# Experts of a routed MLP: inputs split as 128 and 64 rows instead of twice 96, and the next expert's transposes placed ahead of the down projection

## The chip, the cores and the metric

The kernel runs on one core of a Trainium2 chip. The core has five engines with queues of their own: TensorE (PE, matrix products; its weight loads are listed as PEld), VectorE (DVE), ScalarE (ACT), GpSimd (POOL) and SyncE (SP, which here issues transfers). The metric is the device time of one execution in microseconds (us), lower is better. Before the change it is 1702.38 us, the median of three runs (1698.48 to 1706.17).

## The reference, cut to what matters

The model has two layers over 2176 tokens of width 192. The change is in the experts of the first layer's feed-forward part, and this is what they compute: 16 experts, each of which takes the 272 tokens that score highest for it.

```python
E = 16; TOP_K = 2; F_EXP = 4 * D                    # D = 192, F_EXP = 768
capacity = math.ceil(n / E * TOP_K)                 # 272
topk_score, topk_ids = jax.lax.top_k(scores.T, capacity)
xg = x[topk_ids]                                    # (16, 272, 192)
gate = jax.nn.silu(jnp.einsum('ecd,efd->ecf', xg, Wg))
up = jnp.einsum('ecd,efd->ecf', xg, Wu)
out = jnp.einsum('ecf,edf->ecd', gate * up, Wd)
out = out * topk_score[..., None]
y = jnp.zeros((n, d), x.dtype).at[topk_ids.reshape(-1)].add(out.reshape(-1, d))
```

Everything here is fp32. What comes before it (tokens, attention, the choice of the tokens) and behind it (merging y into the stream, the second layer) is the same in both kernels.

## The kernel before, in words

The program is a row of stages. Each has its own instruction streams, one for each engine, joined by semaphores, and a stage begins when the one before is done. The order on an engine is the order in which the code writes it; no scheduler stands between. The stage of the experts, `experts_stage` (L1127), takes the 16 experts one after another.

For one expert e:

- GpSimd has gathered its 272 rows from device memory into `ex_rows`, as three pieces of 91, 91 and 90 rows (L1165). It gathers the rows of all 16 experts first, 48 gathers, and only then does its queue come to the scatters of the results (L1175).
- TensorE transposes the rows (L1228): the 192 inputs are cut into k = 0 and k = 1 of 96 each, so there are 2 x 3 transposes into `ex_p_x`, and ScalarE copies each half to `ex_xT` (L1189), 96 rows by 272 columns.
- Gate and up (L1238): the 768 units are six steps f of 128. In each, the gate is a sum of two products (k = 0, 1) into `ex_p_g`, and up a sum of two into `ex_p_u`. Each product has 96 rows of weights by 128 columns, and streams 272 columns. ScalarE takes silu of the gate (L1197), VectorE multiplies it with up into `ex_hid` (L1208). `ex_p_g` and `ex_p_u` have two buffers each, and step f waits for the product of step f - 2.
- Down (L1245): for each of the three pieces of rows, a sum of six products over the 768 units, streaming 192 columns. It waits for the last `ex_hid`. VectorE scales the result by the score into `ex_yo` (L1213), and GpSimd adds it to `y` in device memory. `ex_yo` has two buffers, and VectorE waits at the first piece of expert e until the scatter of e - 2 has landed and GpSimd says so (L1173).
- When the down products of e are done, SyncE loads the weights of expert e + 2 into the buffer that has come free (L1154 for gate and up, L1155 for down). After the last of them it loads what the next stages need (L49).

On TensorE the order of an expert is: transposes, gate and up, down. The transposes of e + 1 come behind the down products of e, so gate and up of e + 1 have to wait until ScalarE has copied them.

In the built program each product names a shape, its rows and its weight columns rounded up to 32, 64 or 128. Products of up to 32 rows or columns elsewhere in the kernel use parts of the array side by side: the heads of attention (L665) four strips of 32 rows, its sums over values (L720, L724) and the sums of the last stage (L2079) four strips of 32 columns.

A product in fp32 leaves two records in the trace, and a transpose in fp32 one.

## Time and profile before

| | us |
|---|---|
| median of three runs | 1702.38 |
| the profiled execution, its own time | 1700.49 |
| its span in the trace | 1698.7 |
| first transpose of the experts to their last down product | 574.3 to 904.7 |
| one expert, from the start of its down products to that of the next | 19.32 |

| engine | busy, share of the span |
|---|---|
| PE | 1407.0 us, 83% |
| PEld | 811.8 us, 48% |
| DVE | 780.9 us, 46% |
| ACT | 566.3 us, 33% |
| POOL | 519.1 us, 31% |

How to read it: times are from the start of the span. A record of TensorE starts where its columns begin to stream; its end is modelled and lies behind the start of the next, so what a product costs is read from start to start and not from its length. Idle time of an engine stands in brackets behind its row with what released it. The stage of the experts takes 330 of the 1699 us; the page's chain of what ended last ends in the final stage and says nothing of this one.

### The profile page before, as it was taken

The page shows a single profiled execution, that of the slowest core. Times are in us where ns is not written, and L with a number is a line of the kernel's source. Part 1 is how long each engine was busy: PE and PEld are TensorE (multiplying, and loading weights), DVE is VectorE, ACT ScalarE, POOL GpSimd, SP SyncE. Part 2 cuts the span into 40 slices and gives each one's busy share as a digit, 9 for nine tenths or more (in the row PEclk, how much of TensorE's full clock was granted, in tenths as well). Part 3 has the DMA queues.
Part 4 walks back from the last instruction along what each step waited for, and adds up shares of the span by engine and source line. Part 5 has one row for each costly group of instructions (what it writes and reads, how often), then busy time and mean ns, then how long its engine had stood idle before and what let it go on. Part 6 is the DMA issues. An engine that isn't in the chain of part 4 may idle for free. (4 is left out here: it accounts for less than half of the span.)

```text
span 1698.7 us, 25699 instructions
## 1 busy us (share of the span) xinstructions
PE 1407.0 (83%) x9667; PEld 811.8 (48%) x9667; DVE 780.9 (46%) x1934; ACT 566.3 (33%) x928; POOL 519.1 (31%) x604
## 2 busy tenths in 40 slices
PE   1988999998898786999993769856788897898897
PEld 0642677775576675778772235422232222222221
DVE  3333245555356211222121465463747567566565
ACT  0221334332220011111110110034666766657665
POOL 3610001012001665222221131233454534635343
PEclk9975589997789797999996579866999999999999
DMA  9300000000410154433461043026244353442432
GB/s 221 79 1 1 1 2 2 2 3 2 134 33 1 33 130 96 109 94 94 103 172 29 18 81 36 1 71 146 57 115 110 74 133 77 109 114 61 129 96 58
DMA packets 86254, 119.98 MB, mean 71 GB/s; under 512 B 30352, under 2 KB 76288, under 8 KB 84240
## 3 DMA queue, kind: packets, MB, share of 16 engines
q1 hardware_dynamic: 76679, 107.30, 25.8%
q0 software_dynamic: 8192, 6.98, 2.5%
q10 hardware_dynamic: 1260, 4.06, 1.0%
q8 instruction: 78, 1.28, 0.3%
q14 instruction: 45, 0.37, 0.1%
HBM read 100.33 MB, written 17.97 MB: 70 GB/s over the span
## 5 line engine op out<-in xcount | busy, mean ns | idle before, releaser
L1937 DVE TENSOR_TENSOR space<-space,st_p_w 128x448 f32<-128x448 f32 (+1 forms) x480 | 277.0, 605 | 207.2 <-PE st_p_w L2053 180.8
L1816 ACT ACTIVATE space<-st_p_h 128x896 f32<-128x896 f32 (+1 forms) x320 | 284.3, 896 | 175.7 <-PE st_p_h L2040 145.9
L1746 POOL TENSOR_TENSOR space<-space 128x448 f32<-128x448 f32 (+1 forms) x160 | 176.5, 1105 | 289.4 <-ACT space L1816 181.5
L2053 PE MATMUL st_p_w<-st_wts,sel 96*128 96x448 bf16 (+1 forms) x480 | 168.7, 360 | 46.5 <-DVE space L1937 40.6
L2040 PE MATMUL st_p_h<-st_zmov,w1mov 99*128 99x448 bf16 (+1 forms) x640 | 176.0, 357 | 22.7 <-ACT space L1816 17.8
L2079 PE MATMUL st_p_c<-space,st_w 128*32 128x448 f32 (+1 forms) x1280 | 159.1, 553 | 0.0
L2053 PEld LDWEIGHTS st_p_w<-st_wts,sel 96*128 96x128 bf16 x480 | 46.0, 97 | 226.3 <-DVE space L1937 155.9
L1175 POOL DMA_INDIRECT y<-ex_yo,index x48 | 72.3, 1506 | 198.4 <-DVEq L1216 148.1
L1245 PE MATMUL ex_p_y<-space,ex_hid 128*91 128x192 f32 (+1 forms) x576 | 99.6, 332 | 30.2 <-DVE ex_hid L1208 15.3
L1208 DVE TENSOR_TENSOR ex_hid<-ex_sg,ex_p_u 128x272 f32<-128x272 f32 x96 | 42.0, 438 | 173.6 <-ACT ex_sg L1197 173.6
L1238 PE MATMUL ex_p_g<-ex_xT,space 96*128 96x272 f32 x384 | 106.9, 402 | 8.8 <-issue 7.8
L1245 PEld LDWEIGHTS ex_p_y<-space,ex_hid 128*91 128x91 f32 (+1 forms) x576 | 91.3, 161 | 39.8 <-DVE ex_hid L1208 22.2
L1238 PE MATMUL ex_p_u<-ex_xT,space 96*128 96x272 f32 x384 | 105.3, 397 | 0.0
L2040 PEld LDWEIGHTS st_p_h<-st_zmov,w1mov 99*128 99x128 bf16 x640 | 63.0, 100 | 57.8 <-ACT space L1816 26.5
L1197 ACT ACTIVATE ex_sg<-ex_p_g 128x272 f32<-128x272 f32 x96 | 38.1, 397 | 153.6 <-PE ex_p_u L1238 153.6
L1238 PEld LDWEIGHTS ex_p_g<-ex_xT,space 96*128 96x128 f32 x384 | 72.8, 193 | 26.0 <-issue 10.2
L1238 PEld LDWEIGHTS ex_p_u<-ex_xT,space 96*128 96x128 f32 x384 | 74.2, 193 | 15.6
L516 POOL TENSOR_TENSOR at_fid<-at_fsq 68x68 f32<-68x68 f32 x32 | 10.4, 324 | 203.0 <-ACT at_fsq L548 203.0
L1213 DVE TENSOR_SCALAR ex_yo<-ex_p_y,ex_rows 91x192 f32<-91x192 f32 (+1 forms) x48 | 19.8, 414 | 102.7 <-PE ex_p_y L1245 84.2
L582 ACT ACTIVATE at_prob<-at_p_s 68x816 f32<-68x816 f32 x32 | 27.1, 846 | 113.1 <-PE at_p_s L665 113.1
L656 PE MATMUL at_p_m<-xn,const_w_qk 96*128 96x272 f32 x180 | 58.9, 455 | 0.0
L1189 ACT COPY ex_xT<-ex_p_x 96x272 f32<-96x272 f32 x32 | 10.8, 382 | 142.8 <-PE ex_p_x L1228 142.7
(302 smaller groups left out, 2252.9 us busy)
## 6 DMA issues: line engine op xcount, KB each, us to landing
space<-wf SPq DMA_DIRECT2D x128, 224.0 KB, 3.6
space<-in_we_gu SPq DMA_DIRECT2D x16, 1152.0 KB, 7.5
space<-in_we_d SPq DMA_DIRECT2D x16, 576.0 KB, 8.9
space<-wf SPq DMA_DIRECT2D x32, 192.0 KB, 3.3
wt<-st_wT SPq DMA_DIRECT2D x17, 288.0 KB, 2.8
st_wts<-wt SPq DMA_DIRECT2D x24, 168.0 KB, 3.4
w1mov<-w_parts SPq DMA_DIRECT2D x6, 512.0 KB
st_zmov<-z_parts SPq DMA_DIRECT2D x24, 112.0 KB, 4.1
```

The source lines that it names most:

```text
L656: mm = pe.matmul(p_proj[bank], w_qk[:, k, v, c, :], xn[:, k, g * SL:(g + 1) * SL], start=(k == 0), stop=(k == KD - 1))
L1175: pool.indirect_dma_start(out=dram["y"], in_=yo[e % 2][0:ST[r], r, :], in_offset=None, out_offset=bass.IndirectOffsetOnAxis(ap=index[0:ST[ ...
L1197: act.activation(sg[:, f % 2, :], p_g[f % 2][:], ACT.Silu).then_inc(s_sg, 1)
L1208: dve.tensor_tensor(hid[u][:, f, :], sg[:, f % 2, :], p_u[f % 2][:], ALU.mult).then_inc(s_hid, 1)
L1238: mm = pe.matmul(p[f % 2][:], w_gu[u][:, k, v, f * 128:(f + 1) * 128], xT[u][:, k, :], start=(k == 0), stop=(k == KD - 1))
L1245: mm = pe.matmul(p_y[r % 2][0:ST[r], :], hid[u][:, f, r * SW:r * SW + ST[r]], w_d[u][:, f, :], start=(f == 0), stop=(f == FC - 1))
L1746: pool.tensor_tensor(hw[4 * at % 8][:, 0:width(t)], g[2 * at % 3][:, 0, 0:width(t)], wb[at % 4][:, 0:width(t)], ALU.mult).then_inc(s_hwp, 1)
L1816: act.activation(g[at % 3][:, :, 0:width(t)], p_h[at % 2][:, :, 0:width(t)], ACT.Gelu_apprx_tanh).then_inc(s_g, 1)
L1937: dve.tensor_tensor(hw[at % 8][:, 0:width(t)], g[at // 2 % 3][:, m % 2, 0:width(t)], p_w[(by_dve(quad, x) - 1) % 2][:, 0:width(t)], ALU.mu ...
L2040: mm = pe.matmul(p_h[i % 2][:, y, 0:width(t)], w1mov[:, s, c * 128:(c + 1) * 128], zmov[t % 2][:, s, 0:width(t)], start=True, stop=True)
L2053: pe.matmul(p_w[k % 2][:, 0:width(t)], sel[:, c % 8, :], wts[:, 2 * s + c // 8 - HB, 0:width(t)], start=True, stop=True).then_inc(s_pw, 1)
L2079: mm = pe.matmul(p_c[32 * x:32 * x + 32, 0:width(t)], w2[:, 2 * x + hg, c, :], hw[(4 * at + x) % 8][:, 0:width(t)], start=False, stop=(q = ...
```

## The change

Three things are changed, in two functions and in the layout of the weights.

- The 192 inputs are cut as 128 and 64. The first 128 are one product of 128 rows for the gate and one for up. The other 64 stand twice in `ex_xT[:, 1]`: on rows 0 to 63 and again on rows 64 to 127. The weights of the gate for these 64 inputs lie on rows 0 to 63, those of up on rows 64 to 127 (third slice of `w_gu`). So the two short products of a step address different rows of TensorE and different tiles of its result.
- To have the 64 inputs on both halves, each piece of rows is transposed for the lower half and multiplied with the identity for the upper one: one transpose and one plain product for each piece. The semaphores are counted once for each half instead of once for each transpose.
- TensorE's transposes of expert e + 1 stand between gate and up of e and down of e; ScalarE's copies of e + 1 stand, as before, behind its six silu of e.

```diff
-        xT = [sb(st, f"ex_xT{u}", [DK, KD, CAP]) for u in range(2)]
+        xT = [sb(st, f"ex_xT{u}", [128, KD, CAP]) for u in range(2)]
...
-        p_x = [ps(st, f"ex_p_x{k}", [DK, CAP]) for k in range(2)]
+        p_x = [ps(st, f"ex_p_x{k}", [128, CAP]) for k in range(2)]
...
+            def turn(e):
+
+                pe.wait_ge(s_got[e % 2], 48 * (e // 2) + 48)
+                for k in range(KD):
+                    if e:
+                        pe.wait_ge(s_x, KD * (e - 1) + k + 1)
+                    for r in range(3):
+                        slots = slice(r * SW, r * SW + ST[r])
+                        if k == 0:
+                            mm = pe.transpose(p_x[0][:, slots], rows[0:ST[r], e, r, 0:128], ident[0:ST[r], 0:ST[r]])
+                        else:
+                            pe.transpose(p_x[1][0:64, slots], rows[0:ST[r], e, r, 128:D], ident[0:ST[r], 0:ST[r]])
+                            mm = pe.matmul(p_x[1][64:128, slots], rows[0:ST[r], e, r, 128:D],
+                                           ident[0:ST[r], 0:ST[r]], start=True, stop=True)
+                    mm.then_inc(s_xp, 1)
+
+            turn(0)
+            for e in range(E):
...
+                for f in range(FC):
+                    unit = slice(f * 128, (f + 1) * 128)
+                    pe.wait_ge(s_hid, FC * e + f + 1)
+                    for v, p in enumerate((p_g, p_u)):
+                        pe.matmul(p[f % 2][:], w_gu[u][:, v, unit], xT[u][:, 0, :], start=True, stop=False)
+                    for v, p in enumerate((p_g, p_u)):
+                        half = slice(64 * v, 64 * v + 64)
+                        mm = pe.matmul(p[f % 2][:], w_gu[u][half, 2, unit], xT[u][half, 1, :], start=False, stop=True)
+                    mm.then_inc(s_gu, 1)
+                if e + 1 < E:
+                    turn(e + 1)
+                pe.wait_ge(s_hid, FC * (e + 1) + 2)
...
-        gu, part = KD * 2 * F, KD * 2 * F + FC * D
-        w_gu = [space[0:DK, u * part:u * part + gu].rearrange("p (k v f) -> p k v f", k=KD, v=2) for u in range(2)]
+        gu, part = 3 * F, 3 * F + FC * D
+        w_gu = [space[:, u * part:u * part + gu].rearrange("p (v f) -> p v f", f=F) for u in range(2)]
...
-    pl["we_gu"] = gu.reshape(E, 2, F, KD, DK).transpose(0, 4, 3, 1, 2)
+    gu = gu.reshape(E, 2, F, D).transpose(0, 3, 1, 2)
+    pl["we_gu"] = np.concatenate([gu[:, 0:128], gu[:, 128:D].transpose(0, 2, 1, 3).reshape(E, 128, 1, F)], 2)
```

The next two pieces are TensorE's order in the program before the change. First, the start of expert 0: its transposes and the first two steps of gate and up. A row reads line, kind, result and operands, weight columns by streamed columns, and how many in a row; the number in a name is the buffer.

```order
L1228 MATMUL ex_p_x0<-const_ident,ex_rows 96x91 x2
L1228 MATMUL ex_p_x0<-const_ident,ex_rows 96x90
L1228 MATMUL ex_p_x1<-const_ident,ex_rows 96x91 x2
L1228 MATMUL ex_p_x1<-const_ident,ex_rows 96x90
L1238 MATMUL ex_p_g0<-ex_xT0,space 128x272 x2
L1238 MATMUL ex_p_u0<-ex_xT0,space 128x272 x2
L1238 MATMUL ex_p_g1<-ex_xT0,space 128x272 x2
L1238 MATMUL ex_p_u1<-ex_xT0,space 128x272 x2
```

The same place on TensorE in the changed program, from the last piece of the 64 inputs on. L1230 is the transpose for the lower half, L1231 the plain product for the upper one; L1245 are the products of 128 rows, L1248 those of 64.

```order
L1230 MATMUL ex_p_x1<-const_ident,ex_rows 64x90
L1231 MATMUL ex_p_x1<-const_ident,ex_rows 64x90
L1245 MATMUL ex_p_g0<-ex_xT0,space 128x272
L1245 MATMUL ex_p_u0<-ex_xT0,space 128x272
L1248 MATMUL ex_p_g0<-ex_xT0,space 128x272
L1248 MATMUL ex_p_u0<-ex_xT0,space 128x272
L1245 MATMUL ex_p_g1<-ex_xT0,space 128x272
L1245 MATMUL ex_p_u1<-ex_xT0,space 128x272
L1248 MATMUL ex_p_g1<-ex_xT0,space 128x272
L1248 MATMUL ex_p_u1<-ex_xT0,space 128x272
```

There are four products in a step as before, but gate and up alternate, and in each step two products over the whole array are followed by two over 64 rows.

Second, TensorE between expert 0 and expert 1 before the change.

```order
L1238 MATMUL ex_p_g1<-ex_xT0,space 128x272 x2
L1238 MATMUL ex_p_u1<-ex_xT0,space 128x272 x2
L1245 MATMUL ex_p_y0<-space,ex_hid0 91x192 x6
L1245 MATMUL ex_p_y1<-space,ex_hid0 91x192 x6
L1245 MATMUL ex_p_y0<-space,ex_hid0 90x192 x6
L1228 MATMUL ex_p_x0<-const_ident,ex_rows 96x91 x2
L1228 MATMUL ex_p_x0<-const_ident,ex_rows 96x90
L1228 MATMUL ex_p_x1<-const_ident,ex_rows 96x91 x2
L1228 MATMUL ex_p_x1<-const_ident,ex_rows 96x90
L1238 MATMUL ex_p_g0<-ex_xT1,space 128x272 x2
```

And the same place on TensorE in the changed program; L1256 are the down products.

```order
L1248 MATMUL ex_p_g1<-ex_xT0,space 128x272
L1248 MATMUL ex_p_u1<-ex_xT0,space 128x272
L1228 MATMUL ex_p_x0<-const_ident,ex_rows 128x91 x2
L1228 MATMUL ex_p_x0<-const_ident,ex_rows 128x90
L1230 MATMUL ex_p_x1<-const_ident,ex_rows 64x91
L1231 MATMUL ex_p_x1<-const_ident,ex_rows 64x91
L1230 MATMUL ex_p_x1<-const_ident,ex_rows 64x91
L1231 MATMUL ex_p_x1<-const_ident,ex_rows 64x91
L1230 MATMUL ex_p_x1<-const_ident,ex_rows 64x90
L1231 MATMUL ex_p_x1<-const_ident,ex_rows 64x90
L1256 MATMUL ex_p_y0<-space,ex_hid0 91x192 x6
L1256 MATMUL ex_p_y1<-space,ex_hid0 91x192 x6
```

The transposes have moved from behind the down products to ahead of them, they are nine instructions instead of six, and L1230 and L1231 alternate three times. Behind the down products the gate of the next expert follows at once.

## Rows read from the trace of the kernel before

**Rows 1.** The page's costliest groups: lines of the experts

```profile
L1245 PE MATMUL ex_p_y<-space,ex_hid 128*91 128x192 f32 (+1 forms) x576 | 99.6, 332 | 30.2 <-DVE ex_hid L1208 15.3
L1238 PE MATMUL ex_p_g<-ex_xT,space 96*128 96x272 f32 x384 | 106.9, 402 | 8.8 <-issue 7.8 <-ACT ex_xT L1189 1.0
```

**Rows 2.** Windows: busy us of each engine (records), granted clock, DMA share, GB/s

```profile
655.00:905.00 250.00, 230.64 (x1164) 197.38 (x1162) 49.95 (x117) 38.96 (x102) 58.68 (x39) 1.00 0.46 110
649.10:654.50 5.40, 5.05 (x18) 4.09 (x18) 0.70 (x2) 0.67 (x2) 4.41 (x3) 0.50 0.40 49
```

**Rows 3.** Timeline, one expert to the next: start, us, engine, line, [idle before]

```profile
702.58 1.08 PE L1238 MATMUL ex_p_g<-ex_xT,space 96*128 96x272 f32 x4
703.50 1.08 PE L1238 MATMUL ex_p_u<-ex_xT,space 96*128 96x272 f32 x4
705.54 6.09 PE L1245 MATMUL ex_p_y<-space,ex_hid 128*91 128x192 f32 x36 [0.96 <-DVE ex_hid L1208]
711.46 0.64 PE L1228 MATMUL ex_p_x<-const_ident,ex_rows 91*96 91x91 f32 x6
...
712.66 1.16 PE L1238 MATMUL ex_p_g<-ex_xT,space 96*128 96x272 f32 x4 [0.56 <-issue]
...
724.86 0.40 PE L1245 MATMUL ex_p_y<-space,ex_hid 128*91 128x192 f32 x1 [0.96 <-DVE ex_hid L1208]
```

**Rows 4.** Timeline around the long stall at expert 2

```profile
641.60 1.58 POOL L1175 DMA_INDIRECT y<-ex_yo,index  x1 [0.30 <-issue]
...
648.65 0.74 DVE L1213 TENSOR_SCALAR ex_yo<-ex_p_y,ex_rows 91x192 f32<-91x192 f32 x2 [18.54 <-POOLq L1173]
...
649.12 4.14 PE L1245 MATMUL ex_p_y<-space,ex_hid 128*90 128x192 f32 x12 [14.82 <-DVE ex_yo L1213]
...
654.69 1.16 PE L1238 MATMUL ex_p_g<-ex_xT,space 96*128 96x272 f32 x4 [0.52 <-issue]
```

**Rows 5.** Two transposes of 128 columns, then strips of 32 columns

```profile
522.20 0.27 PE L1104 MATMUL se_p_t<-const_ident,se_sel 128*128 128x128 f32 x1
...
522.20 0.38 PE L1104 MATMUL se_p_t<-const_ident,se_sel 128*128 128x128 f32 x2
522.51 0.32 PE L1107 MATMUL se_p_t<-const_ident,se_sel 128*32 128x16 f32 x16
```

**Rows 6.** Timeline of PE in attention: strips of 32 rows, then the whole array

```profile
234.55 0.60 PE L665 MATMUL at_p_s<-at_qm,at_qk 32*68 32x68 f32 x24
235.08 1.19 PE L656 MATMUL at_p_m<-xn,const_w_qk 96*128 96x272 f32 x4
236.10 0.81 PE L685 MATMUL at_p_vx<-const_w_v,xn 96*68 96x192 f32 x4
```

**Rows 7.** The same place, first record of L656 alone, and four records of L665

```profile
235.08 0.50 PE L656 MATMUL at_p_m<-xn,const_w_qk 96*128 96x272 f32 x1
...
388.23 0.39 PE L665 MATMUL at_p_s<-at_qm,at_qk 32*68 32x68 f32 x4
```

**Rows 8.** Timeline of PE in the last stage: 64 rows between two other shapes

```profile
1387.08 0.96 PE L2079 MATMUL st_p_c<-space,st_w 128*32 128x448 f32 x8
1387.97 0.99 PE L2097 MATMUL st_p_l<-st_gg,const_g 64*96 64x448 f32 x2
1388.89 0.36 PE L2053 MATMUL st_p_w<-st_wts,sel 96*128 96x448 bf16 x1
```

**Rows 9.** DMA issues from 655 to 905: count, KB, us to landing

```profile
space<-in_we_gu SPq DMA_DIRECT2D x11, 1152.0 KB, 7.5
space<-in_we_d SPq DMA_DIRECT2D x11, 576.0 KB, 8.7
...
const_key_sel<-in_key_sel SPq DMA_DIRECT2D x1, 384.0 KB, 12.6
```

**Rows 10.** Timeline of SP's queue at the end of expert 13's down products

```profile
866.25 0.32 SPq L1154 DMA_DIRECT2D space<-in_we_gu  x1
...
875.79 0.43 SPq L49 DMA_DIRECT2D const_key_sel<-in_key_sel  x1
```

More of the change, by code:

```diff
@@ L1182, in _ @@
         def _(act):
-            act.sem_inc(s_x, 2 * KD)
-            for i in range(0, E // 2):
-                def turn(u):
-                    e = 2 * i + u
-                    for k in range(KD):
-                        act.wait_ge(s_xp, 3 * KD * e + 3 * (k + 1) + 1)
-                        act.copy(xT[u][:, k, :], p_x[k][:]).then_inc(s_x, 1)
-                for u in range(2):
-                    e = 2 * i + u
-                    turn(u)
-                    for f in range(FC):
-                        act.wait_ge(s_gu, FC * e + f + 1)
-                        act.wait_ge(s_hid, FC * e + f + 1)
-                        act.activation(sg[:, f % 2, :], p_g[f % 2][:], ACT.Silu).then_inc(s_sg, 1)
+            def turn(e):
+                for k in range(KD):
+                    act.wait_ge(s_xp, KD * e + k + 1)
+                    act.copy(xT[e % 2][:, k, :], p_x[k][:]).then_inc(s_x, 1)
+            turn(0)
+            for e in range(E):
+                for f in range(FC):
+                    act.wait_ge(s_gu, FC * e + f + 1)
+                    act.wait_ge(s_hid, FC * e + f + 1)
+                    act.activation(sg[:, f % 2, :], p_g[f % 2][:], ACT.Silu).then_inc(s_sg, 1)
+                if e + 1 < E:
+                    turn(e + 1)
         @block.vector
@@ L1219, in _ @@
         def _(pe):
-            pe.sem_inc(s_xp, 1)
-            for i in range(0, E // 2):
-                for u in range(2):
-                    e = 2 * i + u
-                    pe.wait_ge(s_got[u], 48 * i + 48)
-                    for k in range(KD):
-                        pe.wait_ge(s_x, KD * e + k + 3)
-                        for r in range(3):
-                            pe.transpose(p_x[k][:, r * SW:r * SW + ST[r]],
-                                         rows[0:ST[r], e, r, k * DK:(k + 1) * DK],
-                                         ident[0:ST[r], 0:ST[r]]).then_inc(s_xp, 1)
-                    if i:
-                        pe.wait_ge(s_w[u], 32 * i)
-                    pe.wait_ge(s_x, KD * e + 6)
-                    for f in range(FC):
-                        pe.wait_ge(s_hid, FC * e + f + 1)
-                        for v, p in enumerate((p_g, p_u)):
-                            for k in range(KD):
-                                mm = pe.matmul(p[f % 2][:], w_gu[u][:, k, v, f * 128:(f + 1) * 128],
-                                               xT[u][:, k, :], start=(k == 0), stop=(k == KD - 1))
-                        mm.then_inc(s_gu, 1)
-                    pe.wait_ge(s_hid, FC * (e + 1) + 2)
-                    for r in range(3):
-                        pe.wait_ge(s_free, 3 * e + r + 1)
-                        for f in range(FC):
-                            mm = pe.matmul(p_y[r % 2][0:ST[r], :], hid[u][:, f, r * SW:r * SW + ST[r]],
-                                           w_d[u][:, f, :], start=(f == 0), stop=(f == FC - 1))
-                        mm.then_inc(s_yp, 1)
@@ new lines, in turn @@
+            def turn(e):
+                pe.wait_ge(s_got[e % 2], 48 * (e // 2) + 48)
+                for k in range(KD):
+                    if e:
[9 more added lines that the diff above has]
+                    mm.then_inc(s_xp, 1)
@@ new lines, in _ @@
+            turn(0)
+            for e in range(E):
+                u = e % 2
+                if e >= 2:
+                    pe.wait_ge(s_w[u], 32 * (e // 2))
+                pe.wait_ge(s_x, KD * e + KD)
+                for f in range(FC):
+                    unit = slice(f * 128, (f + 1) * 128)
[6 more added lines that the diff above has]
+                    mm.then_inc(s_gu, 1)
+                if e + 1 < E:
+                    turn(e + 1)
+                pe.wait_ge(s_hid, FC * (e + 1) + 2)
+                for r in range(3):
+                    pe.wait_ge(s_free, 3 * e + r + 1)
+                    for f in range(FC):
+                        mm = pe.matmul(p_y[r % 2][0:ST[r], :], hid[u][:, f, r * SW:r * SW + ST[r]],
+                                       w_d[u][:, f, :], start=(f == 0), stop=(f == FC - 1))
+                    mm.then_inc(s_yp, 1)
```

## The prediction, made before the changed kernel was run

> **What bounds the kernel now.** I read the page's costliest groups first, then the windows, then the timeline of one expert and of the places where TensorE changes between shapes. The groups [rows 1] show that gate and up never wait for results (8.8 us idle over 384 records) and that down does (30.2 us). The windows [rows 2] show TensorE busy 230.64 of 250 us from 655 to 905 at full clock, while VectorE has 49.95, ScalarE 38.96 and GpSimd 58.68. So from 655 on TensorE is the bound, and its instructions from start to start are the time.
>
> One expert takes 724.86 - 705.54 = 19.32 us [rows 3]: down 5.92 (36 records, .164 each), six transposes .48 (.08 each), .72 until ScalarE's copies let the gate start, gate and up 11.08, and 1.12 from the end of the last stream to the first down product, which waits for silu and the multiply. Within gate and up, four records take .92, so a record of 272 columns is .229, and a step of eight 1.833. A group that starts behind a wait is .08 longer (1.16 against 1.08).
>
> The first three experts are another matter. TensorE stands still for 14.82 us in the down products of expert 2, because VectorE waits for GpSimd, whose first scatter starts at 641.60, behind all gathers [rows 4]. The change touches neither the gathers nor the scatters, so this stall ends near 649.1 again, and all that experts 0 to 2 gain or lose ahead of it is swallowed. What counts is the release, 13 experts (3 to 15) and the 12 boundaries between them.
>
> **What a change of shape costs.** The split brings changes of shape, and the trace has them elsewhere. A transpose of 128 columns is followed by the next .11 later, and the strips of 32 columns start .31 - .11 = .20 behind the second [rows 5]: its stream is .107 (128 columns, by .229 for 272), so the change costs .09. Behind a change the second pass is late too: the four records of L656 take 1.02 from start to start and not .92, and the first of them is .50 long where .39 is usual [rows 6, 7]. That is .10 for 128 weight columns. In the 64-row shape (L2097) two records of 448 columns, .375 each, take .92 until the next shape: .17 over, that is .09 for the change and .08 for 96 weight columns [rows 8]. I use .093 for a change, and behind it once .104 for 128 weight columns, .078 for 91 to 96 and .053 for 64.
>
> Strips lie side by side: 12 products of attention leave 24 records, which would take 24 x .06 = 1.4 us in a row, and take .53 with the change behind them, and four records lie within .39 [rows 6, 7]. In the last stage eight records of 448 columns take .89 and not 3.0 [rows 8]. Two strips of 64 rows are not in the trace. I take them like the four, two passes of .229 for both products.
>
> **Gate and up.** A new step is two products over the whole array and a pair:
> first to second record .333 (behind a change), two more .458, last stream and change .322, first pass of the pair .333, second pass with .014 of offset .243, change back .093. Sum 1.782 against 1.833. Laying the short products side by side saves .458, and two changes with their late second passes take .41 of it back. One expert: 6 x 1.782, less the change behind the last step (.093, counted below) and less the late pass at its first step, where down ran in the same shape (.104), is 10.50 against 11.08: .58 gained, times 13 is 7.5 us. Bounds: with no late pass anywhere a step is 1.57 and this gain about 22; with no overlap in the pair at all, four passes in a row, a step is 2.33 and the kernel 43 us (.55 x 78 steps) dearer than my sum.
>
> The Trainium skill speaks against the pair (TensorE: Matmul & The Clock Gate, Part 3): products start and end strictly in program order, and only weight loads overtake. By that, gate's second pass would come ahead of up's first. Whether the strips above start by product or by pass the rows do not say; their total speaks for side by side. What it would make of the time is rival B.
>
> **The boundary.** Before: 1.12 + .48 + .72 = 2.32. After: silu and multiply of the last step still take 1.12, but the transposes now run in that time. From the end of the pair's stream: change .093; three transposes of 128 columns, .183 to the second, .108 to the third (estimated: .08 with 96 weight columns [rows 3], so .107 with 128 if the weight load sets it), .079 until the next. Then three times a transpose and change .171, product's first pass .132, second pass and change .172: 1.42. Sum 1.885, .77 more than the 1.12 that were free, and down's second pass is late by .076. After down the copies have long been made and nothing is waited for. So 1.96 against 2.32: .36 gained, times 12 is 4.4 us. For L1230 and L1231 I take a full change each way, six in all, the dearer reading: nothing in the trace has a transpose into half of the columns. The other end is that they lie side by side without a change between: six passes of .08, boundary about 1.33.
>
> The Trainium skill has a rule for this place (TensorEngine Tiling, Restrictions and Gotchas): tiling by columns excludes transposes of fp32. By it L1230 must go over the whole array, each neighbour is a change, and the sum stays at 1.96. No row here has the case.
>
> Expert 15 turns nothing, and its boundary is the old one.
>
> **The release.** Before, down of expert 2 streamed its last 12 records from 649.12 at .32 each, transposes and copies followed, and the gate began at 654.69, when the lower clock (.50 until then) ended [rows 2, 4]. After, the gate follows at 652.9: 1.8 earlier, but its first 1.6 us run at 1.2 GHz and do half the work, .8 lost. Gain 1.0.
>
> **What costs nothing.** Weights: expert e + 2 is loaded at the end of down of e and needed 10.5 + 1.96 + 5.92 = 18.4 us later; they land 8.7 after issue [rows 9]. It is the same number of bytes on 128 partitions instead of 96. If the cover were gone they would cost only what exceeds 18. The loads for the next stages are issued two experts before the end, land within 22 us (the last is issued 9.5 behind the first and takes 12.6 to land) and have 2 x 18.4 [rows 9, 10]. GpSimd is busy for 58.68 of 250 us and stays below a third at the shorter period [rows 2]. Step f needs `ex_hid` of f - 2, done 1.12 behind its stream, and has 1.78. ScalarE's copies of e + 1 stand behind the last silu of e, so they delay nothing; their 16 more rows of 272 columns take the same.
>
> **Sum.** 7.5 + 4.4 + 1.0 = 12.9 us. The profiled execution took 1700.49 us (span 1698.7 and 1.8 around it), so it would be 1687.6. That execution lies 1.9 below the median of three, 1702.38; against the median I say 1689.5.
>
> **Rivals.**
> A, the forecast: 1689.5, by itself 1684 to 1695.
> B, slower: the two short products do not overlap as products. Gate's two passes (.333 and .229) go first, and up's second pass follows its own first one, again .333 later. Place: every step. Price .333 x 78 = 26 us, so 1715.5. It decides once the pair costs .165 more than the .576 I give it, since 12.9 / 78 is .165. For it: fp32 leaves two passes a product, and no pair of 64 rows is in the trace. Against it: 24 records in .53 us [rows 6].
> C, the weights of the pair's second pass come ahead of time, since the other strip is free: .104 x 78 = 8.1 less, 1681. Against it: in the 64-row shape the second pass was late [rows 8].
> D, L1230 and L1231 lie side by side without changes: .63 x 12 = 7.5 less, 1682. For it: they write different columns. Against it: every change seen cost .09.
> E, the boundary turns into a new wait, or something beside the sum takes back the gain, so that nothing is left: 1697 to 1702. The stall of expert 2 could end later if weight loads come at a worse time for the gathers; the trace has no sign of it.
>
> **How the numbers follow.** A .62, B .10, C .09, D .10, E .09. From the first: 1684 to 1695. The range reaches down to the lower part of C and D and up through E, and leaves out B: 1677 to 1703. A measurement of this kernel can tell about 0.5%, 8.5 us, from no change, so faster begins below 1693.9. A lies below it for .50 of its .62, C and D wholly: faster .69. Same: the rest of A and E, .20. Slower: B and a little for what I have not seen, .11.
>
> **What would show it.** The second record of a step's first product .333 behind the first, and .322 to the pair; the pair's four records in two rounds of two, a few ns apart. If they start one by one, .23 to .33 apart, it is B. The first down product 1.9 behind the end of gate and up with no wait for `ex_hid` before it; if it still waits for it, 1.12, it is D. No ScalarE wait ahead of the gate. The stall of expert 2 ending at 649 within 1 us, and longer or shorter by what experts 0 to 2 changed. An expert of 18.4 us from down to down. The prediction is wrong if this is below 17.7 or above 19.0, or if the stall's end moves by more than 3 us.

## The result, and the profile after

| | median us (runs) | lowest to highest |
|---|---|---|
| before, same chip | 1704.28 (4) | 1698.48 to 1706.89 |
| after | 1675.83 (4) | 1673.56 to 1678.87 |

The changed kernel takes 0.984 of the time of the one before, 95% interval 0.981 to 0.987: 28.4 us less, where 12.9 were forecast, and 1.2 us below the low end of the range. The forecast was right in sign and wrong in size. The profiled execution took 1673.56 us, span 1671.8, against a span of 1698.7. The same instructions mark the stretches in both traces, so the 26.9 us between the spans can be laid out by stretch (each the difference of the starts of two instructions). "Choice stage" below is the stage that chooses the tokens, and "the release" is the moment at which the down products of expert 2 go on after their long stall.

| stretch | before | after | difference |
|---|---|---|---|
| start to the first product of the stage that chooses the tokens | 442.2 | 443.6 | +1.4 |
| from there to GpSimd's first gather | 126.5 | 120.2 | -6.4 |
| first gather to first scatter | 72.9 | 68.7 | -4.1 |
| first scatter to the release of expert 2 | 7.5 | 7.5 | 0 |
| release to the last down record | 255.4 | 239.7 | -15.7 |
| from there to the end | 794.1 | 792.1 | -2.1 |

So 10.5 us went ahead of the release, in stretches whose instructions the change touches only in the layout of a load, and 15.7 behind it. The first and the last row are no effect of the change that could be told from chance: over the traces of this case, whose instructions are the same there, the choice stage starts between 441.6 and 447.4, and the last stretch takes 786.1 to 794.1.

The groups of the page after (busy us, mean ns, idle before and its releaser) and its loads (KB each, us to landing) answer to [rows 1, 9]:

```profile
L1256 PE MATMUL ex_p_y<-space,ex_hid 128*91 128x192 f32 (+1 forms) x576 | 99.2, 332 | 12.5 <-DVE ex_yo L1212 11.6
L1248 PE MATMUL ex_p_g<-ex_xT,space 64*128 64x272 f32 x192 | 70.0, 445 | 0.0
L1245 PE MATMUL ex_p_g<-ex_xT,space 128*128 128x272 f32 x192 | 69.2, 443 | 0.5 <-ACT ex_xT L1187 0.5
...
space<-in_we_gu SPq DMA_DIRECT2D x16, 1152.0 KB, 5.1
space<-in_we_d SPq DMA_DIRECT2D x16, 576.0 KB, 6.3
```

Down hardly waits for `ex_hid` any more (15.3 of its 30.2 us idle before [rows 1]); 11.6 of its 12.5 us idle are the one stall at expert 2. And the loads, the same bytes as before, land in 5.1 and 6.3 us, where the window of before had 7.5 and 8.7 [rows 9]. The shorter landing is what I had not priced.

The timeline of TensorE after, one expert (answers to [rows 3]; start, us, engine, line):

```profile
707.08 0.72 PE L1245 MATMUL ex_p_g<-ex_xT,space 128*128 128x272 f32 x2
707.64 0.62 PE L1245 MATMUL ex_p_u<-ex_xT,space 128*128 128x272 f32 x2
708.19 0.49 PE L1248 MATMUL ex_p_g<-ex_xT,space 64*128 64x272 f32 x1
708.20 0.49 PE L1248 MATMUL ex_p_u<-ex_xT,space 64*128 64x272 f32 x1
708.53 0.39 PE L1248 MATMUL ex_p_g<-ex_xT,space 64*128 64x272 f32 x1
708.53 0.39 PE L1248 MATMUL ex_p_u<-ex_xT,space 64*128 64x272 f32 x1
708.85 0.46 PE L1228 MATMUL ex_p_x<-const_ident,ex_rows 91*128 91x91 f32 x3
709.15 0.24 PE L1230 MATMUL ex_p_x<-const_ident,ex_rows 91*64 91x91 f32 x1
709.32 0.37 PE L1231 MATMUL ex_p_x<-const_ident,ex_rows 91*64 91x91 f32 x2
...
710.62 6.09 PE L1256 MATMUL ex_p_y<-space,ex_hid 128*91 128x192 f32 x36
716.54 0.62 PE L1245 MATMUL ex_p_g<-ex_xT,space 128*128 128x272 f32 x2
```

From 707.08 to 708.85 is one step: 1.77 us. The pair of short products goes in rounds, both first passes within 0.01 us, then both second passes .33 later (a pass is one of the two records that a product in fp32 leaves). From the end of the last stream (708.53 + .23) to down is 1.86 with no wait, and gate follows down at once.

The stall at expert 2, GpSimd's waits among the gathers ahead of it, and what follows it, after (answers to [rows 4]):

```profile
602.41 1.05 POOL L1165 DMA_INDIRECT ex_rows<-rows,index  x1 [2.26 <-DMA ex_rows<-rows,index]
620.30 1.06 POOL L1165 DMA_INDIRECT ex_rows<-rows,index  x1 [1.99 <-DMA ex_rows<-rows,index]
632.47 1.58 POOL L1175 DMA_INDIRECT y<-ex_yo,index  x1 [0.31 <-issue]
...
640.00 3.80 PE L1256 MATMUL ex_p_y<-space,ex_hid 128*90 128x192 f32 x12 [11.58 <-DVE ex_yo L1212]
643.64 0.62 PE L1245 MATMUL ex_p_g<-ex_xT,space 128*128 128x272 f32 x2
```

Before, the same two waits were longer:

```profile
609.16 1.06 POOL L1165 DMA_INDIRECT ex_rows<-rows,index  x1 [4.03 <-DMA ex_rows<-rows,index]
629.45 1.05 POOL L1165 DMA_INDIRECT ex_rows<-rows,index  x1 [4.38 <-DMA ex_rows<-rows,index]
```

Each waits for an earlier gather to land, beside a load that is under way. The down weights of the first load issued in this stage (598.05 before, 594.37 after) took 10.5 us and 7.4, so they were there at 608.5 and 601.8, and the waits end at 609.2 and 602.4. The order is not strict (with the load alone, below, the first wait ended at 597.7 and the weights landed at 598.6), so what the record shows is the sum: with the shorter loads GpSimd waits 4.25 us, with the longer ones 8.41. That is the 4.1 us of the third stretch.

The 6.4 us ahead of it are in the choice stage. Windows of before (busy us of each engine, granted clock, DMA share, GB/s):

```profile
460.00:465.00 5.00, 2.72 (x16) 1.94 (x14) 1.52 (x9) 0.87 (x2) 0.00 (x0) 1.00 0.38 125
465.00:470.00 5.00, 4.98 (x22) 4.17 (x23) 2.22 (x11) 1.50 (x4) 0.00 (x0) 0.68 0.20 57
470.00:475.00 5.00, 5.00 (x16) 3.64 (x16) 1.33 (x6) 1.08 (x3) 0.00 (x0) 0.50 0.09 25
```

and of after:

```profile
460.00:465.00 5.00, 5.00 (x34) 4.22 (x33) 3.21 (x16) 1.91 (x6) 0.00 (x0) 1.00 0.22 65
465.00:470.00 5.00, 5.00 (x30) 4.22 (x30) 3.55 (x17) 2.55 (x7) 0.00 (x0) 1.00 0.20 60
```

Before, TensorE stands for 2.3 us between 460 and 465, and its granted clock is at 0.50 (1.2 GHz) from 466.8 to 480.4. After, neither, and the 11th of the 30 tests of the threshold in this stage comes 29.7 us after its start and not 38.0. A later stretch at half clock is 3.4 us longer (6.8 against 3.4, from 520 on), which takes some of these 8.3 us back, and 6.4 are left at the first gather. What TensorE stood for, before, is in the idle times around the row stores (us, times; first what ScalarE waited for ahead of its copies of the rows, then how long TensorE waited for these copies) and in the landings of this stage:

```profile
  DMA rows<-se_xrow: 3.3, 1
...
  PE se_p_x L1074: 2.3, 1
...
space<-in_we_gu SPq DMA_DIRECT2D x2, 1152.0 KB, 10.1
y<-se_blank SPq DMA_DIRECT2D x4, 408.0 KB, 15.0
space<-in_we_d SPq DMA_DIRECT2D x2, 576.0 KB, 11.3
```

The weights of experts 0 and 1 stand at the head of SP's queue here, then the zeros for `y`, then the stores of the rows. After, the weights landed in 7.1 and 8.5 us and the stores came in time.

### The profile page after: what moved, and what is told of

The parts are those of the page before. It is cut to its first block and busy times, and to the rows that moved or that the text cites. A ratio compares the mean times of both kernels' runs of the same rounds, so it can differ in the third digit from the quotient of the medians.

```text
span 1671.8 us, 25888 instructions
## 1 busy us (share of the span) xinstructions
PE 1408.9 (84%) x9763; PEld 768.1 (46%) x9763; DVE 780.8 (47%) x1934; ACT 567.6 (34%) x928; POOL 519.1 (31%) x604
## 5 line engine op out<-in xcount | busy, mean ns | idle before, releaser
L2051 PE MATMUL st_p_h<-st_zmov,w1mov 99*128 99x448 bf16 (+1 forms) x640 | 174.5, 354 | 22.2 <-ACT space L1827 15.3
L1256 PE MATMUL ex_p_y<-space,ex_hid 128*91 128x192 f32 (+1 forms) x576 | 99.2, 332 | 12.5 <-DVE ex_yo L1212 11.6
L1256 PEld LDWEIGHTS ex_p_y<-space,ex_hid 128*91 128x91 f32 (+1 forms) x576 | 91.2, 161 | 17.4 <-DVE ex_yo L1212 11.9
L1248 PE MATMUL ex_p_g<-ex_xT,space 64*128 64x272 f32 x192 | 70.0, 445 | 0.0
L1248 PE MATMUL ex_p_u<-ex_xT,space 64*128 64x272 f32 x192 | 70.0, 445 | 0.0
L1245 PE MATMUL ex_p_g<-ex_xT,space 128*128 128x272 f32 x192 | 69.2, 443 | 0.5 <-ACT ex_xT L1187 0.5
L1245 PE MATMUL ex_p_u<-ex_xT,space 128*128 128x272 f32 x192 | 60.6, 398 | 0.0
L656 PE MATMUL at_p_m<-xn,const_w_qk 96*128 96x272 f32 x180 | 58.8, 454 | 0.0
L1165 POOL DMA_INDIRECT ex_rows<-rows,index x48 | 50.5, 1052 | 22.2 <-issue 16.2
## 6 DMA issues: line engine op xcount, KB each, us to landing
space<-in_we_gu SPq DMA_DIRECT2D x16, 1152.0 KB, 5.1
```

The source lines that it names most:

```text
L656: mm = pe.matmul(p_proj[bank], w_qk[:, k, v, c, :], xn[:, k, g * SL:(g + 1) * SL], start=(k == 0), stop=(k == KD - 1))
L1165: pool.indirect_dma_start(out=rows[0:ST[r], e, r, :], out_offset=None, in_=dram["rows"], in_offset=bass.IndirectOffsetOnAxis(ap=index[0:ST ...
L1245: pe.matmul(p[f % 2][:], w_gu[u][:, v, unit], xT[u][:, 0, :], start=True, stop=False)
L1248: mm = pe.matmul(p[f % 2][:], w_gu[u][half, 2, unit], xT[u][half, 1, :], start=False, stop=True)
L1256: mm = pe.matmul(p_y[r % 2][0:ST[r], :], hid[u][:, f, r * SW:r * SW + ST[r]], w_d[u][:, f, :], start=(f == 0), stop=(f == FC - 1))
L2051: mm = pe.matmul(p_h[i % 2][:, y, 0:width(t)], w1mov[:, s, c * 128:(c + 1) * 128], zmov[t % 2][:, s, 0:width(t)], start=True, stop=True)
```

## The experiments

Eleven edits and the kernel before once more. "Period" is the time from one expert's first down record to the next one's. The first four runs share 31 runs of the kernel before (median 1700.2), the next four 18 (1700.2), the next three 7 (1697.6), the last has 13 (1702.1).

**The load alone.** The kernel before, with only the gate and up weights loaded in the new layout. It computes gate and up from weights in the wrong places.

```
-  sp.dma_start(w_gu[u][:], dram["we_gu"][u])    # 96 partitions x 12288 bytes
+  sp.dma_start(w_in[u][:], dram["we_gu"][u])    # 128 partitions x 9216 bytes
```

> The kernel before, with one thing of the change: the gate and up weights come in the new layout, 128 partitions of 9216 bytes instead of 96 of 12288, the same bytes. The products still read them as 96 rows, so the experts' result is not the reference's. Theory W (the partitions of the load moved the end of the long stall): issue to landing falls from 7.5 and 8.7 us to about 5.1 and 6.3 as in the changed kernel; GpSimd's two long waits among the gathers fall from 4.0 and 4.4 us to about 2.2 each; first gather to first scatter takes 68.7 us instead of 72.9; TensorE's work is as before (19.32 us an expert); the kernel is 4 us faster, too little for three rounds to tell. Rival M (it was the moment at which the loads came): landings and waits stay at 7.5 to 8.7 and 4.0 to 4.4, first gather to first scatter stays at 72.9.

1688.19 us, ratio 0.993 (0.990 to 0.995): 12.0 us less without one changed instruction on TensorE, where 4 were expected: the expectation left out the choice stage too. Its trace has 120.1 us from the start of the choice stage to the first gather and 68.3 to the first scatter, as after, with GpSimd's waits at 1.58 and 2.26, and the stall of expert 2 ends at 639.7. All periods but the one with the stall are 19.32, as before. Its window:

```profile
460.00:465.00 5.00, 5.00 (x34) 4.21 (x33) 3.25 (x17) 1.89 (x5) 0.00 (x0) 1.00 0.22 64
```

**Transposes ahead, alone.** The kernel before with 96 and 96 inputs and the narrow loads; only the order on TensorE and ScalarE is the new one.

```
+  if e + 1 < E:
+      turn(e + 1)        # transposes of the next expert
   pe.wait_ge(s_hid, FC * (e + 1) + 2)
```

> The kernel before with only the order changed: six transposes of expert e + 1 ahead of the down products of e, inputs still 96 and 96, weights on 96 partitions. By the rows of before: transposes (.48) lie inside the 1.12 us wait for silu and multiply, and the .48 + .72 behind down go; an expert takes 19.32 - 1.20 = 18.12 us, less than the 18.23 of the changed kernel. 12 boundaries give 14.4 us, the release at expert 2 another 1.8 less what the lower clock takes. Theory W: loads still on 96 partitions, so the gathers' two waits stay near 4 us each and first gather to first scatter at 72.9. Rival M: the loads come earlier here too, so it falls to about 69. Time: 1688 to 1690 under W, 4 less under M.

1685.25 us, ratio 0.990 (0.988 to 0.993): 15.0 less. The period is 18.05 (18.12 was expected), shorter than the 18.23 of the changed kernel. One boundary in it:

```profile
711.34 1.08 PE L1241 MATMUL ex_p_u<-ex_xT,space 96*128 96x272 f32 x4
712.25 0.64 PE L1226 MATMUL ex_p_x<-const_ident,ex_rows 91*96 91x91 f32 x6
713.38 6.09 PE L1250 MATMUL ex_p_y<-space,ex_hid 128*91 128x192 f32 x36 [0.48 <-DVE ex_hid L1207]
719.30 1.08 PE L1241 MATMUL ex_p_g<-ex_xT,space 96*128 96x272 f32 x4
```

Six transposes of one shape lie wholly within the wait for `ex_hid`. The waits of GpSimd are 4.50 and 4.80, and the low clock from 467.7 to 481.3 is there, as in every kernel here with the loads of 12288 bytes at the head of the choice stage. In this trace a second stretch of that stage ran at half clock too, for 23.9 us, and the first gather came 136.4 us after the stage's start, though the stage is the same, instruction for instruction, as in the kernel before:

```profile
529.10:553.00 23.90, 23.07 (x114) 17.71 (x115) 7.35 (x13) 1.19 (x3) 3.72 (x7) 0.50 0.00 1
```

**The split with the transposes behind down.**

```
-  if e + 1 < E:
-      turn(e + 1)
   pe.wait_ge(s_hid, FC * (e + 1) + 2)
   ...                    # down
+  if e + 1 < E:
+      turn(e + 1)
```

> The changed kernel with the transposes put back behind the down products: the split of 128 and 64 alone. Step of gate and up 1.773 us as in the changed kernel against 1.833. Boundary: 1.12 wait, nine transposes and products with six changes of shape about 1.6, copies about .7: 3.4 us against 2.32 before. An expert about 19.9 us against 19.32: 13 times .6 = 8 us lost behind the stall, 4 us won at the gathers (theory W); 1706 to 1711 in all. If the split by itself is as good as the whole change (rival), it is 1676 to 1680.

1695.39 us, ratio 0.997 (0.994 to 1.000). The period is 19.88, .56 longer than before. It has the wide load, so it stands against the run of the load alone: 7.2 us slower, and .56 x 13 is 7.3. The 1706 to 1711 that were expected missed by 11 us: the loss behind the stall was as reckoned, but the load gave 12 us and not 4.

**The kernel before again**, with no edit.

> The kernel before once more, for a second trace of the stages ahead of the experts, whose instructions the change does not touch. In the first pair of traces the changed kernel reached the first gather 5.0 us earlier, and the trace of before has a stretch of 1.2 GHz from 466.8 to 480.4 us in the choice of tokens that the other has not. Theory C (chance): the first gather moves by several us between traces of one kernel. Rival: it stays at 568.7 in every trace of before's code ahead of the experts and at 563.7 with the changed layout.

1700.58 us, ratio 1.001 (0.998 to 1.004). The low clock is there again, 25 us after the start of the choice stage (472.2 to 485.8, start 447.4), as in the first trace. The first gather came 5.6 us later than in the first trace, but only because the stage began 5.2 later; from its start it took 127.0 us. The four traces with the 12288-byte loads at the head of the stage have 126.5, 126.9, 127.0 and, with the long stretch of low clock above, 136.4; the seven with the wide loads have 119.2 to 120.2. So the 6.4 us are no chance of one pair of traces.

**The cost of shapes, at the boundary.** In the changed kernel the pair of L1230 and L1231 is replaced by two plain transposes.

```
-  pe.transpose(p_x[1][0:64, slots], rows[0:ST[r], e, r, 128:D], ...)
-  mm = pe.matmul(p_x[1][64:128, slots], rows[0:ST[r], e, r, 128:D], ...)
+  pe.transpose(p_x[1][:, slots], rows[0:ST[r], e, r, 64:D], ...)
+  mm = pe.transpose(p_x[1][0:64, slots], rows[0:ST[r], e, r, 128:D], ...)
```

> The changed kernel, but the short half of the rows is put on both halves of the array's columns by two plain transposes, one of which writes 128 rows and the other 64, so the boundary between experts holds no product on 64 columns side by side and fewer changes of shape. By the theory of shapes (a change of shape costs some 0.09 us and lays the second pass open): the period of an expert falls from 18.23 to about 17.5 us, 0.7 x 15 = 11 us in all, 1665. Rival, the boundary is bound by the copies of ScalarE and not by the shapes: the period stays within 0.1 us of 18.23, 1676. Second rival, the transpose of 128 columns costs its columns and eats the gain: period 17.9 to 18.1.

1662.69 us, ratio 0.980 (0.976 to 0.985). The period is 17.50, the saving of .73 as expected. With that the boundary is back at the 1.12 us that silu and the multiply take, and down waits a little for `ex_hid` again, so more could not have been saved here. Its boundary:

```profile
651.32 0.46 PE L1228 MATMUL ex_p_x<-const_ident,ex_rows 91*128 91x91 f32 x3
651.62 0.24 PE L1230 MATMUL ex_p_x<-const_ident,ex_rows 91*128 91x91 f32 x1
651.70 0.24 PE L1231 MATMUL ex_p_x<-const_ident,ex_rows 91*64 91x91 f32 x1
```

The transposes follow each other by .08, in 128 and in 64 columns alike; in the changed kernel L1231 starts .17 to .20 behind L1230, its second pass .13 later, and the next L1230 .17 behind that.

**The cost of shapes, in a step.** The parts of a step alternate: full, short; then short, full.

```
+  for part in (0, 1) if f % 2 == 0 else (1, 0):
       for v, p in enumerate((p_g, p_u)):
+          first, last = part == f % 2, part != f % 2
           # part 0: the full product, part 1: the short one
```

> The changed kernel, but a step of gate and up takes its parts in the order full, short and the next one short, full, so that there is one change of shape per step where there were two. By the theory of shapes: a step takes about 1.58 us instead of 1.773, six steps and so the period are about 1.0 to 1.15 us shorter (17.1 to 17.2), 15 to 17 us in all, 1660. Rival, the steps are paced by ScalarE's Silu and VectorE's product and the shape change lies in that cover: step and period as in the changed kernel, 1676.

1656.71 us, ratio 0.976 (0.972 to 0.980), period 17.08, 1.15 less. The last round of a short pair and the next ones, up to a change of shape:

```profile
641.55 0.39 PE L1252 MATMUL ex_p_g<-ex_xT,space 64*128 64x272 f32 x1
641.56 0.39 PE L1252 MATMUL ex_p_u<-ex_xT,space 64*128 64x272 f32 x1
641.78 0.39 PE L1252 MATMUL ex_p_g<-ex_xT,space 64*128 64x272 f32 x1
641.79 0.39 PE L1252 MATMUL ex_p_u<-ex_xT,space 64*128 64x272 f32 x1
642.01 0.39 PE L1252 MATMUL ex_p_g<-ex_xT,space 64*128 64x272 f32 x1
642.02 0.39 PE L1252 MATMUL ex_p_u<-ex_xT,space 64*128 64x272 f32 x1
642.34 0.72 PE L1248 MATMUL ex_p_g<-ex_xT,space 128*128 128x272 f32 x2
```

A round starts about .23 behind the one before it (.223 to the nanosecond), and the full product, in another shape, .32 behind the last round.

**Gathers and scatters by turns**, in the kernel before.

```
+  for e in range(4):
+      gather(e)
+  for e in range(E):
+      scatter(e)
+      if e + 4 < E:
+          gather(e + 4)
```

> The kernel before, but GpSimd issues the gathers of experts 0 to 3 first, and then the scatters of expert e and the gathers of expert e+4 by turns. It takes the stall at expert 2 away and with it what swallows the gain of the first three experts. The theory that GpSimd's queue of gathers is the whole of the stall: the third interval between down projections falls from 36.7 us to 19.3, no wait over 1 us of TensorE there, the time falls by 14 to 18 us, to 1685. Rival, the stall only moves, because each scatter that adds must wait for the one before it to land and the gathers now stand between them: the period of later experts grows above 19.5 us and the time falls by less than 5 us. Second rival, other transfers (the weights of experts 2 and 3) come late in place of it: a wait of 3 us or more at expert 2 stays on the weights.

1681.02 us, ratio 0.990 (0.986 to 0.994): 19.2 less. All periods are 19.32, the third one too, which was 36.72. In the down products of the second expert and in those after them there is only the wait for `ex_hid`:

```profile
610.83 6.09 PE L1253 MATMUL ex_p_y<-space,ex_hid 128*91 128x192 f32 x36 [0.96 <-DVE ex_hid L1216]
```

So the stall was the queue of gathers and nothing behind it; 17.4 us are the third period, and the rest of the 19.2 is within the interval (10 to 24).

**First loads behind the row stores**, in the kernel before.

```
-  for u in range(2): ...  # load w_gu[u], w_d[u]
   sp.wait_ge(s_c, 1)
   ...                     # zeros for y, stores of the rows
+  for u in range(2): ...  # load w_gu[u], w_d[u]
```

> The kernel before (96 partitions of 12288 bytes each in every load), but in the stage that chooses the tokens the four weight loads of experts 0 and 1 are issued behind the stores of the rows instead of at the head of the queue. Theory, the 5 to 7 us that the changed kernel gains ahead of the first gather are those stores, which in the kernel before wait behind the narrow loads, hold ScalarE up and let TensorE's clock drop: here the stretch at half clock about 20 us after the stage's start is gone, and from the stage's start to the first gather it takes 120 us as with the wide loads, not 126.5; the time falls by 5 to 7 us. Rival, the speed of the load itself matters elsewhere in the stage (ports, the order of the stage's end): 126 us as before. Second rival, the loads now end late and hold up the stage's end: more than 127 us.

1694.97 us, ratio 0.997 (0.994 to 0.999): 5.2 less, as expected. The windows show the wait and the low clock gone with the loads still narrow, and a later stretch that is low instead:

```profile
460.00:465.00 5.00, 5.00 (x32) 3.92 (x31) 2.79 (x15) 3.18 (x7) 0.00 (x0) 1.00 0.17 48
465.00:470.00 5.00, 5.00 (x33) 4.26 (x31) 3.19 (x15) 2.22 (x6) 0.00 (x0) 1.00 0.21 60
...
525.00:545.00 20.00, 20.00 (x98) 15.41 (x97) 5.08 (x8) 1.19 (x3) 1.69 (x4) 0.50 0.00 1
```

The stage's 11th test of the threshold comes 29.9 us after its start, in the kernel before 38.0, after 29.7. This profiled execution then gives 8 us back at 522.8 to 546.7 (127.6 us to the first gather, where 120 were expected) and is the slowest of its ten (1687.8 to 1704.7). In the narrow kernel with the same edit further down that stretch is 6.8 us long, as with the wide loads. The late loads are not its cause: the trace of the transposes ahead, alone, has the same long stretch (23.9 us from 529.1) with the loads at the head. What sets it is open.

**Everything together.** First both edits of shape in the changed kernel, then the turns of gathers and scatters as well, and last the kernel before with its 96 and 96 inputs and its narrow loads, but transposes ahead, turns, and late first loads.

> The changed kernel with both edits of 'twice' and 'alternate'. If the cost of shapes is the whole of what they took away, and TensorE stays the bound, the two savings add up: period of an expert 18.23 - 0.73 - 1.15 = 16.35 us (16.2 to 16.5), time about 1647. Rival, with TensorE shorter the other engines become the bound (ScalarE's Silu and VectorE's product in a step, the copies at the boundary, or the weights that are loaded in one period): period 16.7 or more with a wait of TensorE on them, time 1655.

1648.15 us, ratio 0.970 (0.966 to 0.974). The period is 16.49, at the upper end of what was expected, and not 16.35: with the boundary this short a wait of .25 for `ex_hid` comes back. Two steps take 3.15, 1.575 each.

> The kernel 'both' with GpSimd's gathers and scatters issued by turns as in 'interleaved'. The gathers' queue as the whole of the stall: the third interval between down projections is as long as the others (16.4 us), the time falls by another 14 to 17 us against 'both', to about 1631. Rival, at 16.4 us a period GpSimd's three scatters and three gathers, each scatter waiting for the one before to land, or the weights that land in the first two experts' time, become the bound: one or more periods above 17 us, the time 1638 or more.

1627.92 us, ratio 0.960 (0.955 to 0.964): 69.7 less than before, and faster than the changed kernel as well. All fifteen periods are 16.49. Down waits for `ex_hid` alone:

```profile
L1268 PE MATMUL ex_p_y<-space,ex_hid 128*91 128x192 f32 (+1 forms) x576 | 97.4, 328 | 4.7 <-DVE ex_hid L1215 4.7
L1255 PE MATMUL ex_p_g<-ex_xT,space 128*128 128x272 f32 x192 | 65.3, 422 | 0.5 <-ACT ex_xT L1195 0.5
```

> The kernel before with its 96 and 96 inputs and its narrow loads, with three of the edits that were tried one by one: next expert's transposes ahead of the down projection ('ahead_96'), gathers and scatters by turns ('interleaved'), first weight loads behind the row stores ('late_loads'). It asks whether any of the change's gain needs the 128 and 64 inputs. If it doesn't, the parts add up: periods of 18.05 us throughout (1.27 x 15 = 19 us), the stall gone (17.4 less 1.3), the choice stage 6 us shorter less what the clock takes back: 1700 - 19 - 16 - 5 = 1660, between 1654 and 1667. Rival, the narrow loads themselves (8 to 10 us of landing in a period of 18) hold the experts up once the stall is gone: a wait at expert 2 or later on the weights, time 1670 or more.

1654.40 us, ratio 0.974 (0.970 to 0.978): 43.2 less than before and, by the two ratios to the kernel before, some 17 less than the changed kernel, without the split. Its periods are 18.05 throughout, and from the choice stage to the first gather it takes 119.6 us, so in this trace the late loads do there all that the wide ones do.

**Short packets.** Still 96 partitions, but two loads of 6144 bytes a partition where there was one of 12288.

```
-  sp.dma_start(w_gu[u][:], dram["we_gu"][u])
+  for k in range(KD):
+      sp.dma_start(w_gu[u][:, k], dram["we_gu"][u][:, k])
```

> The kernel before, still 96 partitions, but each load of gate and up is issued as two of 6144 bytes a partition where there was one of 12288. It asks what of the wide load is the gain: more partitions, or shorter packets. If the number of partitions sets it (96 of 128 reach only part of what the transfer could use), both loads together land no sooner, the packets take about 400 ns each where the one took 806, w_d lands 7.7 to 9 us after its issue, and the time is 1700 like before. If the length of the packet sets it (a packet of 12288 bytes is slower per byte than two of 6144), packets of 6144 bytes take well under 300 ns, w_d lands about 6 to 7 us after issue, the rows' stores in the choice stage come in time, and the time falls to 1688 to 1693.

1688.91 us, ratio 0.993 (0.990 to 0.996), the time that the second theory (length of the packet) gave. But the packets of 6144 bytes took 376 ns (median of 3072), as the first theory (number of partitions) gave: by the byte nearly as slow as the 806 ns of 12288 (1536 of them), .061 against .066 ns, while 9216 bytes to 128 partitions took 347 ns (2048), .038 a byte. The down weights, 4608 bytes to each of 128 partitions, give a second length there: 178 ns in the trace after (2048), .039 a byte. Landings lie between those of before and after:

```profile
space<-in_we_gu SPq DMA_DIRECT2D x32, 576.0 KB, 6.5
space<-in_we_d SPq DMA_DIRECT2D x16, 576.0 KB, 7.8
...
460.00:465.00 5.00, 3.58 (x24) 2.84 (x23) 2.02 (x11) 1.78 (x5) 0.00 (x0) 1.00 0.24 71
465.00:470.00 5.00, 5.00 (x34) 4.22 (x33) 2.79 (x16) 2.12 (x7) 0.00 (x0) 1.00 0.18 52
```

ScalarE waits 2.4 us for the rows' store and not 3.3, TensorE stands for 1.4 us and not 2.3, and the clock stays at 1.00: the low stretch is gone whole, with .9 us of the wait. Two lengths of packet on either number of partitions, and the time by the byte goes with the partitions; the gain in time needed only a little of it. Why halved packets land sooner at nearly the same speed by the byte, and what makes 96 partitions slower, stays open.

## Why the prediction was wrong, step by step

**The step that failed** is in the first part: "The change touches neither the gathers nor the scatters, so this stall ends near 649.1 again, and all that experts 0 to 2 gain or lose ahead of it is swallowed." The second half held: the release followed the first scatter by 7.5 us in both. The first half did not: it ended at 640.0. The change issues no gather and no scatter otherwise, but it issues the loads that share their DMA engines, and under "What costs nothing" I wrote "It is the same number of bytes on 128 partitions instead of 96." and priced only whether the weights would come in time. They always did, and their duration still mattered, to others: 4.1 us to GpSimd's gathers and 6.4 in the choice stage, whose SP queue starts with two pairs of these loads and which I did not read at all. The run of the load alone shows that it is the load: its stall ends at 639.7, and it is 12.0 us faster (8 to 17 by its interval), of the changed kernel's 27. The Trainium skill has the rule (DMA: Bandwidth & Descriptors, Rules for kernel authors): for the most bandwidth, 128 partitions and at least 1 MiB a transfer. For the partitions the trace agrees: the load has 1152.0 KB in both layouts, and a byte of a packet took .038 ns on 128 of them and .066 on 96.

The text set "if the stall's end moves by more than 3 us" as its own test of being wrong, and that was the right place to look.

**What held.** A step: forecast 1.782, measured 1.77. The pair: two rounds of two, so rival B is refuted. The rule that I had set beside it (the Trainium skill, TensorE: Matmul & The Clock Gate, Part 3), that products start and end in program order, is not contradicted: gate's product starts .007 us ahead of up's, and its last pass starts .007 ahead of up's last. Wrong was what I drew from it, that gate's second pass would come ahead of up's first: up's first starts .007 behind gate's first and .33 ahead of gate's second. Rival C is refuted (.33 from round to round), and D as well: L1231 starts .17 to .20 behind L1230 and not beside it, and the run with plain transposes recovered .73 a period. The rule of the Trainium skill that tiling by columns excludes fp32 transposes (TensorEngine Tiling (Array Packing), Restrictions and Gotchas) agrees with that. The wait for `ex_hid` ahead of down is gone. The period: forecast 18.4, measured 18.23. Of the .15 between 18.38 and 18.23, .076 is a term that the sum has twice: down's late second pass is in the 5.92 us of down already, since in down of before the second record starts .236 behind the first as well, and not .162. Without it the boundary was forecast at 1.885 and measured 1.86, and the step was .01 shorter six times. The 1.86 is in part luck: the three transposes of 128 columns took .30 and not .37, the nine records behind them 1.47 and not 1.42. The copies of ScalarE, which grew by 32 rows for each half and not by 16, took 386 ns for 381.

**What was mis-sized.** Behind the release the sum had 12.9 and the trace 15.7. Twelve times, an expert with its boundary was shorter by 1.09 and not by .94 (18.38 by the sum), which is 1.8 of the difference; the release term was 1.9 and not 1.0, since the full clock came back 3.3 us after the release (643.3) where I kept the 5.4 of before (654.5), which is .9 more.

**Where the gain lay.** I gave 7.5 us to the split and 4.4 to the boundary. Taken apart it is otherwise. Transposes ahead of down are worth 1.27 a period by themselves (15.0 us in the time). The split on top of that costs .18 a period: it takes .56 off gate and up (11.01 to 10.45), but its six changes of shape fill the 1.12 of the wait for `ex_hid` and run over to 1.86, which is .74. Only at the last boundary, where nothing is transposed, does it gain: that period is 17.50 against 18.05. With the transposes behind down it costs .56. Its profit is the load that it made possible, and the shape of a step that, once alternated, is .26 shorter than the old one. The parts add up within the noise: -12.0 for the load, 12 x -1.27 for the order, 12 x .18 less .55 for the split is -25.6; the changed kernel's 0.984 of 1700.2 is -27.4, with an interval of -22 to -33.

## What to carry to other kernels

Price a changed load by its duration for everyone that shares the DMA engines, in every stage that issues it, even where its own data are never late; here a load on 96 partitions landed later than the same bytes on 128 (7.5 us against 5.1). Changes of tile shape between these products cost about .09 us each on TensorE and a late second pass behind each, so order the products to make few of them, and fill a wait with work of one shape. Take a change apart before crediting its headline part: here that part cost time on TensorE until the order within a step was mended.

## What the hardware showed that I had not expected

- A wait of 2.3 us of TensorE was followed by 13.6 us at half clock, and the tests of the threshold behind it came 8 us late; one of 1.4 us in the same place was followed by none.
- 9216 bytes to each of 128 partitions: 347 ns a packet. 4608 to each of 128: 178. 12288 to each of 96: 806. 6144 to each of 96: 376. In the window of the choice stage the first made the loads land in 7.1 and 8.5 us, the second in 10.1 and 11.3.
- Two fp32 products on rows 0 to 63 and 64 to 127 run pass by pass side by side, .006 to .007 us apart, with 272 columns in .22 to .23 us a round: as fast as one.
- Transposes into 128 columns and into 64 follow each other by .08 us without the cost of a change; from one set of 64 columns to the other, by transpose and product in turn, it is .17 to .20, and from the first to the second pass of the product .13.
